# Loading the first input slab alone in four parts, and moving bias rows, patches and finishes in a fused attention and expert block

### Which function is being tuned?

```python
def _L0_attn_ref(x, Wqkv, bqkv, Wr, br):          # 16 heads of 64, window w = 128
    q, k, v = split(x @ Wqkv.T + bqkv)
    content = q @ k.T / 8
    offsets = clip(j - i, -w, w) + w
    rp = q @ Wr.T + br                             # 257 relative positions
    attn = softmax(content + take_along_axis(rp, offsets))
    return attn @ v
def _L0_ffn_ref(x, ...):                           # 2 shared, 16 routed experts, top 4
    shared = sum over shared experts of gelu(x @ up.T) @ down.T
    gate = top-4 of softmax(x @ router_w.T)
    routed = sum over experts of (gelu(x @ up.T) * gate) @ down.T
    return shared + routed
x = x + _L0_attn_ref(layernorm(x), ...)
x = x + _L0_ffn_ref(layernorm(x), ...)
```

### What does the change do?

The first x slab is loaded in four parts with a semaphore each; the nine constants move from the SyncE queue to the head of the GpSimd queue, and the weights there wait until all four parts of the slab have landed. VectorE, and no longer ScalarE, squares the first slab, and the first K projection waits for each normalised pair of chunks in place of the whole slab. The third slab is issued behind the store of the eleventh projection result (index 10) and no longer ahead of all stores. The bias rows of the first group are copied from SBUF to SBUF ahead of their store, with no way through HBM. On VectorE the bias rows of blocks 2 and 3 move behind the first patch, the patch of a group moves one reciprocal ahead, and the finishes of the last two groups are spread over the experts with index 3 and 4. The K and V loads of the next pair of heads are issued some steps later.

```diff
+    def sync_e_first(E):
+
+        E.wait_ge(v_e, 1)
+        for hh in range(2):
+            for n in range(2):
+                E.dma_start(out=qaug[0][hh][64 + n:65 + n, :].rearrange("p (v q) -> p v q", v=4),
+                            in_=bass.AP(f32s, 0, [[8192, 128], [1, 8192]]).bitcast(BF16)[
+                                hh:64:16, 8192 + n * 2048:8704 + n * 2048]
+                            ).then_inc(d_er[0], 16)
+
...
     def sync_program(E):
-        sync_x(E, 0)
-        for dst, s in ((iden_bf[:, :], iden_i.ap()), (iota_sb[:, :], iota_i.ap()),
-                       (nbr[:, :], nbr_i.ap()),
-                       (hsel[:, :].rearrange("p (f c) -> p f c", f=8), hsel_i.ap()),
-                       (bq_sb[:, :], bq_i.ap()), (bk8_sb[:, :], bk_i.ap()),
-                       (f32c[0:1, 2048:3072], bv_row.ap()),
-                       (bedge[0:64, :], bedge_i.ap()),
-                       (f32c[0:1, 3072:3584], brpad_i.ap())):
-            E.dma_start(out=dst, in_=s).then_inc(d_const, 16)
+        for i in range(4):
+            E.dma_start(out=xslab[0][:, i * 1024:(i + 1) * 1024].rearrange("p (c q) -> p c q", c=2),
+                        in_=bass.AP(xT, i * 256 * S, [[S, 128], [128 * S, 2], [1, 512]])
+                        ).then_inc(d_xs[i], 16)
         sync_x(E, 1)
...
         E.dma_start(out=wraug[67:68, :], in_=rowbf[0:1, 1536:2048]).then_inc(d_br, 16)
-        E.wait_ge(v_xln, 1)
-        sync_x(E, 2)
         for s_i in range(8):
...
                             in_=kst[g % 4]).then_inc(d_kst[g % 4], 16)
+                if g == 10:
+
+                    E.wait_ge(v_xln, 1)
+                    sync_x(E, 2)
             if s_i == 1:
...
                 if s_i == 7 and tc == 2:
+                    sync_e_first(E)
                     sync_e_store(E, 0)
-                    sync_e_rows(E, 0)
                 E.wait_ge(v_v, 2 * kc + 2)
...
     def gpsimd_program(E):
+        for dst, s in ((bk8_sb[:, :], bk_i.ap()), (f32c[0:1, 2048:3072], bv_row.ap()),
+                       (f32c[0:1, 3072:3584], brpad_i.ap()), (bq_sb[:, :], bq_i.ap()),
+                       (iden_bf[:, :], iden_i.ap()), (iota_sb[:, :], iota_i.ap()),
+                       (nbr[:, :], nbr_i.ap()),
+                       (hsel[:, :].rearrange("p (f c) -> p f c", f=8), hsel_i.ap()),
+                       (bedge[0:64, :], bedge_i.ap())):
+            E.dma_start(out=dst, in_=s).then_inc(d_const, 16)
         E.dma_start(out=wraug[0:64, :], in_=wrpadT.ap()).then_inc(d_w, 16)
...
+
+        for i in range(4):
+            E.wait_ge(d_xs[i], 16)
         for dst, src, sem in ((wk, wkT, d_wk), (wq, wqT, d_wq), (wv, wvT, d_wv)):
...
         for ch in range(1, 8):
-            E.wait_ge(t_pv, max(4 * (ch - 1), 1) * NKC)
+
+            E.wait_ge(t_pv, 2 * NKC if ch == 1 else 4 * (ch - 1) * NKC + 6)
             gpsimd_k_load(E, ch)
...
         mm(E, OA[:, :], mean_bf[:, :], xlnsl[s_i % 3][:, c * 512:(c + 1) * 512], c == 0, c == 7)
-        E.wait_ge(s_sq, n + 1)
+        if s_i == 0:
+            E.wait_ge(v_sq0, c + 1)
+        else:
+            E.wait_ge(s_sq, n - 7)
         mm(E, OB[:, :], mean_bf[:, :], xsq[c % 2], c == 0, c == 7).then_inc(t_sq, 1)
...
             x_s = xlnsl[s_i % 3]
-            E.wait_ge(v_xln, s_i + 1)
             if s_i == 0:
                 E.wait_ge(d_wk, 128)
+            else:
+                E.wait_ge(v_xln, s_i + 1)
             n_g = pr_base[s_i + 1] - pr_base[s_i]
...
                     for dc in range(8):
+                        if g == 0 and dc % 2 == 0:
+                            E.wait_ge(v_xc, dc // 2 + 1)
                         r = mm(E, PP[g % 2][:, :],
...
                 E.wait_ge(d_q[g % 2], 32 * (g // 2 + 1))
-                E.wait_ge(d_er[g % 2], 32 * (g // 2 + 1))
+                E.wait_ge(d_er[g % 2], 32 * (g // 2 + 1) + (0 if g % 2 else 32))
                 if qblk == 0:
...
                             E.wait_ge(d_q[gr % 2], 32 * (gr // 2 + 1))
-                            E.wait_ge(d_er[gr % 2], 32 * (gr // 2 + 1))
+                            E.wait_ge(d_er[gr % 2], 32 * (gr // 2 + 1) + (0 if gr % 2 else 32))
                         tensor_rp(E, gr, jr)
...
                 E.drain()
+                if s_i == 0:
+                    E.drain().then_inc(v_xc, 1)
                 if k == 11:
...
+        for c in range(8):
+            if c % 2 == 0:
+                E.wait_ge(d_xs[c // 2], 16)
+            if c >= 2:
+                E.wait_ge(t_sq, c - 1)
+            x_c = xslab[0][:, c * 512:(c + 1) * 512]
+            E.tensor_mul(xsq[c % 2], x_c, x_c).then_inc(v_sq0, 1)
         for k in range(12):
...
         vector_edges(E, 0)
-        vector_bias_rows(E, 2)
-        vector_bias_rows(E, 3)
         for g in range(NG - 2):
...
                 vector_patch(E, 0)
+                vector_bias_rows(E, 2)
+                vector_bias_rows(E, 3)
             vector_edges(E, g + 1)
             vector_out(E, g)
-            vector_finish(E, g, [0, 1])
+            vector_finish(E, g, [0])
             vector_patch(E, g + 1)
-            vector_finish(E, g, [2, 3])
+            vector_finish(E, g, [1, 2, 3])
         vector_rp(E, NG - 1)
...
                     vector_act(E, th, e, i)
-                    if th == 0 and e == 3 and i % 2:
-                        vector_finish(E, NG - 2, [i // 2])
+                    if th == 0 and e in (3, 4) and i in (1, 4, 6, 7):
+                        vector_finish(E, NG + e - 5, [(1, 4, 6, 7).index(i)])
                     if th == 0 and i % 2:
...
                     vector_gateT(E, 1)
-                if th == 0 and e == 2:
-                    vector_finish(E, NG - 1)
                 if e > 2:
...
         n = s_i * 8 + c
-        if c == 0:
-            E.wait_ge(d_x[s_i % 2], 16 * (s_i // 2 + 1))
+        if s_i == 0:
+            if c % 2 == 0:
+                E.wait_ge(d_xs[c // 2], 16)
+        elif c == 0:
+            E.wait_ge(d_x[s_i % 2], 16 * ((s_i + 1) // 2))
             if s_i >= 3:
...
         E.copy(xlnsl[s_i % 3][:, c * 512:(c + 1) * 512], x_c).then_inc(s_cast, 1)
+        if s_i == 0:
+            return
         if n >= 2:
```

More of the change, by code:

```diff
@@ L221, in build_program @@
     d_x = sems("d_x0 d_x1")
+    d_xs = sems("d_xs0 d_xs1 d_xs2 d_xs3")
+    v_sq0, v_xc = sems("v_sq0 v_xc")
     d_vst = sems("d_vst0 d_vst1")
```

### What did one profiled run look like?

The page is one execution under the profiler, slowest core; times in us unless marked ns, Lnnn a source line. Parts: engine busy times, 40 slices in busy tenths (PEclk is TensorE's granted clock), DMA queues, the critical chain, the costliest instruction groups (busy, mean ns, idle before and its releaser), DMA issues.

```text
span 2485.4 us, 38083 instructions; the slowest of 8 cores (2460.7 to 2485.4 us)
## 1 busy us (share of the span) xinstructions
PE 2362.0 (95%) x11860; PEld 1096.6 (44%) x11860; DVE 1444.5 (58%) x2411; ACT 1318.0 (53%) x1604; POOL 136.7 (5%) x144
## 2 busy tenths in 40 slices
PE   1999998999899999999999998999999999999999
PEld 0444443544444444444444443444444444444444
DVE  3565574555545554555555687576766645556556
ACT  1443434999899998999999941222221111111110
POOL 3000020000000000000000000000000000000000
PEclk8999998999999998999999999999999999999999
DMA  9332414543433423343433326444554574555563
GB/s 179 126 106 97 139 64 121 129 111 95 111 95 90 107 80 82 94 108 95 111 95 94 87 34 102 77 77 79 92 93 77 85 143 71 99 84 80 82 99 92
DMA packets 188386, 241.25 MB, mean 97 GB/s; under 512 B 9666, under 2 KB 141826, under 8 KB 186148
## 3 DMA queue, kind: packets, MB, share of 16 engines
q0 software_dynamic: 64816, 98.94, 23.8%
q1 hardware_dynamic: 123380, 139.87, 20.2%
HBM read 257.42 MB, written 63.50 MB: 129 GB/s over the span
## 4 chain that ended last, share of the span: by engine, by line
PE 78%; DVE 7%; DVEq 6%; DMA 5%; issue 2%; ACT 2%; SPq 1%; ACTq 0%; POOL 0%; POOLq 0%
PE SP L463 54%; PE OA L463 12%; PE OB L463 12%; DVEq L863 2%; DVE edgt L860 2%; DMA big<-e_hbm 1%; DVEq L884 1%; DMA f32s<-wupT 1%; DVE big L992 1%; DMA rp_hbm<-f32s 1%; DMA big<-q_hbm 1%; DMA f32c<-brpad 1%; DVE f32s L765 0%; ACT f32c L1190 0%; DMA k_hbm<-bfc 0%
## 5 line engine op out<-in xcount | busy, mean ns | idle before, releaser
L1234 ACT ACTIVATE bfc<-SP 128x1024 bf16<-128x1024 f32 x1024 | 964.8, 1048 | 88.8 <-PE SP L463 79.2
L463 PE MATMUL SP<-big 66*128 66x512 bf16 (+4 forms) x3008 | 788.7, 356 | 35.1 <-DVEq L794 12.6
L463 PE MATMUL SP<-big,f32s 128*128 128x512 bf16 x2880 | 640.5, 380 | 12.9 <-DVE x_own L1001 5.6
L1190 ACT ACTIVATE f32c<-SP 128x512 f32<-128x512 f32 x256 | 152.5, 597 | 680.9 <-PE SP L463 656.2
L463 PEld LDWEIGHTS SP<-big,f32s 128*128 128x128 bf16 x2880 | 280.9, 98 | 357.1 <-issue 22.4
L463 PEld LDWEIGHTS SP<-big 66*128 66x128 bf16 (+1 forms) x3008 | 274.4, 98 | 370.0 <-issue 148.8
L463 PE MATMUL OB<-bfc,f32s 128*128 128x512 bf16 x1024 | 392.2, 383 | 6.6 <-DVE edgt L883 6.6
L463 PE MATMUL OA<-bfc,f32s 128*128 128x512 bf16 x1024 | 394.0, 385 | 0.3 <-DVE edgt L881 0.2
L992 DVE TENSOR_TENSOR big<-f32c,bfc 128x512 bf16<-128x512 f32 x256 | 175.8, 691 | 252.9 <-ACT f32c L1190 249.5
L765 DVE CAST f32s<-SP 128x257 bf16<-128x257 f32 x256 | 110.0, 430 | 225.0 <-PE SP L463 198.0
L1001 DVE TENSOR_TENSOR x_own<-x_own,SP 128x512 f32<-128x512 f32 x288 | 194.2, 686 | 71.8 <-PE SP L463 70.1
(11 more groups left out here) (151 smaller groups left out, 1726.0 us busy)
## 6 DMA issues: line engine op xcount, KB each, us to landing
f32s<-wupT POOLq DMA_DIRECT2D x36, 1024.0 KB, 12.8
rp_hbm<-f32s SPq DMA_DIRECT2D x32, 1024.0 KB, 4.6
big<-rp_hbm SPq DMA_DIRECT2D x32, 768.0 KB, 5.3
big<-wdnT POOLq DMA_DIRECT2D x18, 1024.0 KB, 8.2
f32s<-wdnT POOLq DMA_DIRECT2D x18, 1024.0 KB, 8.3
big<-q_hbm SPq DMA_DIRECT2D x64, 256.0 KB, 6.2
x_own<-xT SPq DMA_DIRECT2D x4, 2048.0 KB, 11.2
big<-xT SPq DMA_DIRECT2D x4, 2048.0 KB, 11.0
```

Of the source, the lines that this page charges most:

```text
L463: return E.matmul(dst, lhsT, rhs, start=start, stop=stop, skip_group_check=True)
L1190: E.activation(dst, UP[u % 2], AF.Gelu).then_inc(s_u, 1)
L1234: E.activation(pch[c % 4], SP[qk_bank[c][0]][:, :], AF.Exp).then_inc(s_exp, 1)
```

### How fast was the old version?

| what | value |
|---|---|
| median of 3 runs | 2484.74 us (2484.36 to 2485.48) |
| profiled execution, its own time | 2486.89 us |
| profiled execution, span of the slowest core | 2485.4 us (core 4; the cores lie from 2460.7 to 2485.4) |
| TensorE matmul (PE) busy | 2362.0 us, 95% of the span |
| VectorE (DVE) busy | 1444.5 us, 58% |
| ScalarE (ACT) busy | 1318.0 us, 53% |
| chain that ended last, by engine | PE 78%, DVE 7%, DVEq 6%, DMA 5%, issue 2%, ACT 2% |

### What was predicted before the run?

TensorE, busy for 95% of the span, was taken to set the end, so only its waits pay. The terms 15 + 12 + 4.8 + 5 + 4 sum to about 41 us, giving 2444 us, between 2431 and 2459 us.

### Faster or slower?

Faster: a run takes 0.92% less time than it did.

The changed kernel takes 0.9908 of the time of the kernel before (95% interval 0.9889 to 0.9926), 0.9908 x 2484.55 (the median of the kernel before, run beside it) = 2461.7 us: faster by 23 us, where 41 us were forecast, and 3 us above the top of the range. Single runs range from 2460.64 to 2524.74 us, because in some of them one die ran at a lower clock; all ratios and medians here leave such runs out. In the profiled execution (2464.38 us) the slowest core is core 0 with 2462.7 us.

The account below looks back on a forecast made before the run.

Parts of the forecast that it names:

- the 15 + 12 + 4 us: Gains forecast for the start (15 us), the patch waits in attention (12 us) and the spread finishes in the experts (4 us).
- 4.8 us for the casts of the relative positions: In attention, the longest wait for these casts, 4.8 us, was to end because the bias rows leave its way.
- 5 us for the bias rows: In attention, of 6.7 us of waits, the first 3.0 us go, and later K and V loads save perhaps 2 us.
- The start gives 15 us: At the start, earlier constants and slab, VectorE squares and projection by pairs were to save 15 us.
- The constants and the slab: At the start, both were expected at about 13 us, with the following chain some 13 us earlier.
- squares on VectorE and a projection that follows the pairs: At the start, squares beside ScalarE's copies and a first projection following the pairs were to give about 4 us more.
- the next limit: At the start, K weights issued at about 14 us were to be there at about 36 us, with the first pair.
- The patch costs 12.6 us, and 12 us of it return: In attention, seven patch waits cost 12.6 us; moving one 3.35 us VectorE reciprocal behind the patch was to save 12 us.
- In the experts 4 us return: In the experts, two finishes in a row cost a 4.9 us wait; spreading them was to return about 4 us.
- The strongest way to the other side: Late weights stall Q and V projections and delayed loads open new waits: about 2490 us; chance of slower 0.03.

Follow-up runs that it names:

- the start alone: Kernel before with only the four-part first slab ahead of weights, constants on GpSimd's queue, VectorE squares, projection by pairs and later third slab: 2473.5 us, ratio 0.9943.

### Why the kernel became faster, and by half of what was forecast

The main cause of the gain is that TensorE stands still less at the start and at the patches. With the start alone the kernel took 0.9943 of the time before (14 us less), with the patch moved alone 0.9953 (12 us less), with the finishes spread alone 0.9981 (5 us less, at the edge of what can be told). Their sum is 31 us, the 15 + 12 + 4 us forecast for these three, and the whole change gave 23 us.

The forecast failed at its two other terms, 4.8 us for the casts of the relative positions and 5 us for the bias rows. The first gave nothing. In place of the second the change made two waits of its own, 9.8 and 4.5 us on core 4, with about 14 us of work at a granted clock of 0.50 behind them. With the two moves that cause them undone together (the loads of the second pair of heads released after the first group again, and the bias rows of blocks 2 and 3 ahead of the loop) and all else left as changed, the kernel took 2445.5 us, 0.9824 of the time before (0.9766 to 0.9882, where the whole change has 0.9889 to 0.9926). The two ratios lie 21 us apart; the two waits and half of the work at the lower clock make 14.3 + 7 = 21 us, an estimate from the rows of core 4.

That 2445.5 us is close to the forecast 2444 us is in part luck. Its 44 us (29 to 58 by the interval) hold nothing for the casts, and they are 13 us more than the three parts gave alone, a difference within the noise of these runs that no run takes apart.

Point by point, with the step of the prediction first:

- "The start gives 15 us." Right in size, 14 us (7 to 21) with the start alone, though by other steps. The constants and the slab were expected at 13 us; the last constant landed at 15.6 us on core 4, 10.4 us earlier than before. From there to the chain's first projections it took 34.3 us in place of 35.1 us (49.95 us in place of 61.16 us), so that squares on VectorE and a projection that follows the pairs gave under 1 us there, and not 4 us. The K weights were expected as the next limit; on six of the eight cores it was the normalised pairs, and the weights only on core 0, by 20.9 us of waiting, and at first on core 7, by 11.3 us.
- "The patch costs 12.6 us, and 12 us of it return." Right in time, 12 us (8 to 16) with the patch moved alone, but by luck in the way it was added up: TensorE no longer waits for the patch and so comes earlier to the casts of the relative positions on the same engine, where 3.8 us come back, and to the query and bias rows, where 1.6 us do (core 4). What makes up for this, by the trace, is the clock, which the sum left out: about 31 us at a granted clock of 0.50 between 502 and 1460 us became about 10 us.
- "The wait of 4.8 us for the casts ends because the bias rows leave its way." Wrong. In the whole change, without the bias rows in its way, it was 5.4 us on core 4, and with them put back alone 4.7 us. VectorE had two reasons to wait there, and the trace of before showed the one that came last by little: the bias rows ended at 420.16 us, and the cast began at 420.42 us. Behind it stood the store of the relative positions of group 0, which must have left the one buffer that the casts of group 1 write. In the kernel before, SyncE's next transfer, which waits for that store, left 0.6 us ahead of the bias rows' end:

```profile
419.58 0.37 SPq L285 DMA_DIRECT2D big<-rp_hbm  x1
```

  So no more than about 0.6 us could be won by moving the bias rows away. This row of VectorE in the kernel after (core 4) shows it idle for 6.26 us and released by that store:

```profile
409.90 0.43 DVE L791 CAST f32s<-SP 128x257 bf16<-128x257 f32 x1 [6.26 <-DMA rp_hbm<-f32s]
```

- "The wait for the bias rows loses 3.0 us at the first group, and later K and V loads give perhaps 2 us." This is the step that failed most: for the second pair of heads its sign was wrong. The first 3.0 us only changed their releaser: there TensorE now waits 1.8, 0.6 and 1.3 us (core 4, 384 to 390 us), the longest of them for a V result. The loads of the second pair were released after the second group, and left at 472.47 us between the query rows (471.49 us) and the bias rows (473.20 us) of group 3, for which TensorE then waited 9.8 us. With these loads put back alone, that wait went away on every core and the kernel took 2456.5 us, far above the 2445.5 us with both moves undone, because the loads now met the load of the relative positions of group 1, which took 16.99 us and cost 10.7 us of waiting. That load was late because of the other move: SyncE's program waits for the bias rows of blocks 2 and 3 ahead of the store of group 1's relative positions, and the rows had been put behind the patch. With the bias rows put back alone the wait for the relative positions went away, 3.8 to 11.2 us by core for the bias rows of group 3 were left, and two runs took 2457 us. Only with both put back did both waits end.
- "In the experts 4 us return." Right by the trace (with that part alone 6.9 us of waits became 3.2 us and the clock there rose from 0.96 to 1.00 on core 4), unsettled by the time.
- "The strongest way to the other side: late weights, and delayed loads that open new waits." This counter-case named the load of the relative positions (4.5 us) and late weights, which came for the K projection of core 0 alone: its first two projections ended at 58.2 us, 3.8 us behind those of core 4. It did not name the K and V loads that met the bias rows, the larger wait. The sum gave none of this a price: the predicted 41 us hold every wait that the change closes and none that it opens.

The later release for the pairs after the second, and the first bias rows inside SBUF, were not run alone. In the trace of the kernel after no core has a wait for query or bias rows behind 502.6 us, where the kernel before had 1.1 to 7.2 us of them on five of the eight cores (three, 7.2 us together, on core 4); so for these later pairs the move may well have gained, which is not shown by a run.

### What carries over to other kernels?

A wait has as many releasers as it has conditions, and the trace names the last: before a piece of work is moved out of a wait's way, look up what else the waiter needs and when that was ready. A bulk load that no one needs soon is best released where no small, urgent transfer leaves in the same microseconds; list what each queue issues around the new place, on every queue, and what waits behind it in the same engine's program, before it is moved. Parts that look independent can be tied by a queue's fixed order, so test undoing them together as well as one by one. A wait is priced by its own length and by the work behind it at the lower clock, and a move by the waits that it opens as well as by those that it closes.

### What did the runs show of the hardware?

- Small transfers of one queue take longer beside bulk transfers of another. In the kernel after, 470 to 500 us on core 4 (DMA issues, KB each, median us to landing), the query rows of group 3 on SyncE's queue took 13.6 us, while the K and V loads left by GpSimd's; with both moves undone, and these loads elsewhere, the same rows took 8.0 us (the median of all query rows is 6.2 us):

```profile
big<-k_hbm POOLq DMA_DIRECT2D x2, 512.0 KB, 13.0
f32s<-v_hbm POOLq DMA_DIRECT2D x2, 512.0 KB, 18.2
x_own<-xT SPq DMA_DIRECT2D x1, 1024.0 KB, 20.5
big<-rp_hbm SPq DMA_DIRECT2D x1, 768.0 KB, 8.1
big<-q_hbm SPq DMA_DIRECT2D x2, 256.0 KB, 13.6
```

  The Trainium skill, "DMA: Bandwidth & Descriptors", section "Issuing engines are not separate DMA queues", says that transfers started by different engines run on the same 16 DMA engines and interleave. The trace agrees, with 13.6 us against 8.0 us. How far ahead the loads leave goes with the wait: 0.04 us ahead of the bias rows it was 1.9 us (core 7 of the kernel after), 0.73 us ahead 9.8 us (core 4), 1.30 us ahead 11.0 us (core 0).
- A wait of TensorE can be followed by the lower clock. On core 4 of the kernel after, which stood still from 483.0 to 492.8 us, the granted clock was 0.50 from 485.5 to 502.6 us, so that the first 9.8 us of work behind the wait ran at the lower level. Not every wait does it: in the kernel before TensorE waited 1.9 us for the patch, until 550.0 us, and the granted clock was 1.00 from 548 to 556 us. The Trainium skill, "TensorE: Matmul & The Clock Gate", section "What's actually happening", tells of a gate with a half and a full rate, 1.2 and 2.4 GHz; the trace agrees, with a granted clock of 0.50 and 1.00.
- The first loads differ by core. The K weights took 13.0 us to land in the median on core 0 of the kernel after, but the last of the eight loads, issued at 18.27 us, landed at 52.26 us, 34 us later, and TensorE waited 20.9 us for it; with the start alone core 0 did not wait for weights, and core 1 did, 10.1 us. Which transfers held it up was not found out.
